# Three of sixteen edge tiles picked by TensorE out of rows loaded in sequence

## The edit

For u = 1, 2 and 3, tile 0 of the group is no longer gathered by GpSimd. SyncE loads 384 consecutive rows of the table (three to a partition) from a start that the sort stage works out for each such tile; VectorE makes three f32 source one-hots for the three tiles at once, once a trip; TensorE picks the rows by three f32 matmuls of 272 columns into one PSUM bank (`fetch`, in the groups u = 0, 1, 2); ScalarE copies them to the row buffer (`move_row`). In VectorE's order the products of group k+2 go from ahead of the messages of k+1 to behind the sums of k. If a tile's edges don't lie within 384 rows, a flag sends the program to its other way of doing the stage.

```diff
 U = 4
 BASE = NB + 1
 assert BASE ** U < 1 << 24
+BY_PE, SPAN = U - 1, 3
+WINDOW = SPAN * P
 BU = 7
 assert NB % BU == 0
 
...
                 step(dve.tensor_copy(r["words"].bitcast(I32), four[:, :, 0]))
                 step(dve.tensor_scalar(lane_room[:, 0:SC], t.keys[at].bitcast(I32), 255, None, ALU.bitwise_and))
                 dve.tensor_copy(gnn_lanes, lane_room[:, 0:SC]).then_inc(lanes_ready, 1)
+                by_pe = t.keys[at].bitcast(I32)[:, 0:SC].rearrange("p (u e) -> p u e", u=U)[:, U - BY_PE:, 0:P]
+                source, number, offset = (ow[n].rearrange("p (t e) -> p t e", t=BY_PE) for n in ("source", "number", "offset"))
+                step(dve.tensor_scalar(source.bitcast(I32), by_pe, 8, 0x1FFF, ALU.arith_shift_right, ALU.bitwise_and))
+                step(dve.tensor_copy(ow["number"], ow["source"].bitcast(I32)))
+                step(dve.tensor_scalar(ow["start"], number[:, :, 0], float(NP - WINDOW), None, ALU.min))
+                step(dve.tensor_copy(ow["start_no"].bitcast(I32), ow["start"]))
+                step(dve.tensor_tensor(offset, number, ow["start"].unsqueeze(2).broadcast_to([P, BY_PE, P]), ALU.subtract))
+                step(dve.tensor_scalar(ow["offset_b"].bitcast(BF16), ow["offset"], -float(P), None, ALU.add))
+                step(dve.tensor_scalar(ow["number"], ow["number"], float(N), None, ALU.is_lt))
+                step(dve.scalar_tensor_tensor(ow["offset"], ow["offset"], float(WINDOW - 1), ow["number"], ALU.is_gt, ALU.mult))
+                dve.tensor_reduce(ow["beyond"], ow["offset"], AX.X, ALU.max).then_inc(windows_ready, 1)
                 dve.wait_ge(t.moved, t.moves(8, 0) + t.banks)
                 dve.tensor_scalar(t.keys[at].bitcast(I32).rearrange("p (q c) -> p q c", c=t.chunks),
                                   t.keys[1 - at].bitcast(I32).rearrange("p (c q) -> p q c", c=t.chunks),
                                   (1 << 21) - 1, None, ALU.bitwise_and).then_inc(list_ready, 1)
                 dve.wait_ge(list_saved, 16)
                 dve.wait_ge(lanes_saved[GNN], 16)
+                dve.wait_ge(offsets_saved, 16)
+                dve.wait_ge(starts_saved, 16)
+                dve.wait_ge(beyond_saved, 16)
 
             def pair_up():
 
...
 def groups_near(nc, m, g, n, index, lane):
 
 
+
+
+
+
     groups, trips, W = g.s // g.j, g.s // g.j // U, g.wh + 1
     s = region(m.slots, [(f"rows{u}", TG * g.row) for u in range(U)] + [(f"one_hot{u}", TG * P) for u in range(U)]
                + [(f"lanes{u}", TG * P // 2) for u in range(U)] + [(f"one_hot_t{o}", TG * P // 2) for o in range(2)]
                + [("lane_here", 1)] + [(f"index{u}", TG) for u in range(U)] + [(f"z{o}", TG * 2 * H) for o in range(2)])
+    f = region(m.weights[:, 3 * g.s * g.tp:], [(f"window{t}", SPAN * g.row) for t in range(BY_PE)]
+               + [(f"source_one_hot{r}", BY_PE * P) for r in range(SPAN)] + [("offsets", BY_PE * P // 2), ("own", SPAN)])
+    windows = [f[f"window{t}"].rearrange("p (r w) -> p r w", r=SPAN) for t in range(BY_PE)]
+    source_one_hot = [f[f"source_one_hot{r}"].rearrange("p (t e) -> p t e", t=BY_PE) for r in range(SPAN)]
+    offsets = f["offsets"].bitcast(BF16).rearrange("p (t e) -> p t e", t=BY_PE)
+    ps_row = m.four[:, 0:g.row]
     rows = [s[f"rows{u}"].rearrange("p (t w) -> p t w", t=TG) for u in range(U)]
     one_hot = [s[f"one_hot{u}"].rearrange("p (t n) -> p t n", t=TG) for u in range(U)]
     one_hot_t = [s[f"one_hot_t{o}"].bitcast(BF16).rearrange("p (t n) -> p t n", t=TG) for o in range(2)]
...
     def block_of(word, u, j):
         return word // BASE ** ((u * g.j + j) % U) % BASE
 
+    def by_pool(u):
+
+        return range(int(u >= U - BY_PE), TG)
+
     def pool(eng):
         def gather(i, u, more):
             eng.wait_ge(indexed, i * U + u + 1)
...
             if not isinstance(i, int) or i:
                 eng.wait_ge(summed, (i - 1) * U + u + 1)
                 alone(eng)
-            for t in range(TG):
+            for t in by_pool(u):
                 eng.indirect_dma_start(out=rows[u][:, t, :], out_offset=None, in_=m.table[g],
                                        in_offset=bass.IndirectOffsetOnAxis(ap=slot_index[u][:, t:t + 1], axis=0)
                                        ).then_inc(gathered[u], 16)
...
                 eng.wait_ge(one_hot_t_ready, k - U + 1)
             eng.dma_start(lanes_at[u], m.lanes[g][bass.ds(k * TG, TG), :].unsqueeze(0).broadcast_to([P, TG, P])
                           ).then_inc(lanes_in[u], 16)
+            if u == 0 and (not isinstance(i, int) or i):
+                fetch_offsets(i)
+            if u < BY_PE and (not isinstance(i, int) or i):
+                fetch_window(i, u)
+
+        def fetch_offsets(i):
+            if not isinstance(i, int) or i:
+                eng.wait_ge(source_ready, i)
+            eng.dma_start(offsets, m.offsets[bass.ds(i, 1), :].rearrange("o (t e) -> o t e", t=BY_PE).broadcast_to([P, BY_PE, P])
+                          ).then_inc(offsets_in, 16)
+
+        def fetch_window(i, t):
+            if not isinstance(i, int) or i:
+                eng.wait_ge(fetched, (i - 1) * BY_PE + t + 1)
+                alone(eng)
+            start = eng.value_load(m.start_of[0:1, bass.ds(i * BY_PE + t, 1)], min_val=0, max_val=NP - WINDOW)
+            eng.dma_start(windows[t], m.table[g][bass.ds(start, WINDOW), :].rearrange("(p r) w -> p r w", r=SPAN)
+                          ).then_inc(windows_in[t], 16)
+
+        fetch_offsets(0)
+        for t in range(BY_PE):
+            fetch_window(0, t)
         loop(eng, lanes, peel_first=True)
 
     def act(eng):
...
             eng.copy(slot_index[u], index[:, bass.ds((i * U + u) * TG, TG)]).then_inc(indexed, 1)
 
         def group(i, u, more):
-            k = i * U + u
+            if u >= U - BY_PE:
+                move_row(i, u)
             if more(U):
-                eng.wait_ge(gathered[u], i * (16 * TG) + 16 * TG)
+                eng.wait_ge(gathered[u], (i + 1) * (16 * len(by_pool(u))))
                 alone(eng)
                 indices(i + 1, u)
+
+        def move_row(i, u):
+            eng.wait_ge(fetched, i * BY_PE + u - (U - BY_PE) + 1)
+            if not isinstance(i, int) or i:
+                eng.wait_ge(summed, (i - 1) * U + u + 1)
+            eng.copy(rows[u][:, 0, :], ps_row).then_inc(moved, 1)
+
         for u in range(U):
             indices(0, u)
         eng.wait_ge(n("decoded"), 2)
-        loop(eng, group)
+        loop(eng, group, peel_first=True)
 
     def dve(eng):
         def one_hots(k, u, arrivals):
...
             eng.wait_ge(lanes_in[u], arrivals * 16)
             eng.tensor_scalar(one_hot_t[u % 2], lanes_at[u], s["lane_here"], None, ALU.is_equal).then_inc(one_hot_t_ready, 1)
 
+        def source_one_hots(i):
+
+            if not isinstance(i, int) or i:
+                eng.wait_ge(fetched, i * BY_PE)
+            eng.wait_ge(offsets_in, i * 16 + 16)
+            for r in range(SPAN):
+                ins = eng.tensor_scalar(source_one_hot[r], offsets, f["own"][:, r:r + 1], None, ALU.is_equal)
+            ins.then_inc(source_ready, 1)
+
         def products(k, u, arrivals):
 
             o = u % 2
             eng.wait_ge(terms_at_edges, k + 1)
-            eng.wait_ge(gathered[u], arrivals * (16 * TG))
+            if u >= U - BY_PE:
+                eng.wait_ge(moved, (arrivals - 1) * BY_PE + u - (U - BY_PE) + 1)
+            eng.wait_ge(gathered[u], arrivals * (16 * len(by_pool(u))))
             eng.tensor_tensor(z3[o], rows[u][:, :, g.acc + H:], ps_e[o], ALU.mult).then_inc(z_ready, 1)
 
         def messages(k, u):
...
             word = next_word(eng, i, u, word)
             if more(3):
                 one_hots(k + 3, (u + 3) % U, i + 1 + (u + 3) // U)
+            if more(1):
+                messages(k + 1, (u + 1) % U)
+            if u == 0 and more(U):
+                source_one_hots(i + 1)
+            add(k, u, word)
             if more(2):
                 products(k + 2, (u + 2) % U, i + 1 + (u + 2) // U)
-            if more(1):
-                messages(k + 1, (u + 1) % U)
-            add(k, u, word)
 
         word = None
         step = Steps(eng, start_step)
         step(eng.tensor_copy(lanes_of_block, m.iota_n[:, :]))
         step(eng.tensor_scalar(s["lane_here"], m.before[:, 0:1], -1.0, None, ALU.mult))
+        step(eng.tensor_scalar(f["own"], m.iota_n[:, 0:SPAN], -float(P), None, ALU.add))
+        for _ in range(SPAN):
+            step(eng.tensor_scalar(f["own"], f["own"], s["lane_here"], None, ALU.add))
+        source_one_hots(0)
         one_hots(0, 0, 1)
         one_hots(1, 1, 1)
         products(0, 0, 1)
...
                                             start=c == 0, stop=c == 2)
             last.then_inc(terms_at_edges, 1)
 
+        def fetch(i, t):
+
+            eng.wait_ge(source_ready, i + 1)
+            eng.wait_ge(windows_in[t], i * 16 + 16)
+            if not isinstance(i, int) or i or t:
```

(32 more changed lines are left out.)

## The computation

```python
idx_i, idx_j = (edge_index[0], edge_index[1])        # 206250 edges with the loops
Wh = (h @ W.T + b).reshape(N, HEADS, HEAD_DIM)       # N 6250, 4 heads of 64
alpha_src = jnp.einsum('nhd,hd->nh', Wh, a_src)
alpha_dst = jnp.einsum('nhd,hd->nh', Wh, a_dst)
e = jax.nn.leaky_relu(alpha_src[idx_i] + alpha_dst[idx_j], NEG_SLOPE)
m = jax.ops.segment_max(e, idx_i, num_segments=N)
ex = jnp.exp(e - m[idx_i])
denom = jax.ops.segment_sum(ex, idx_i, num_segments=N)
att = ex / denom[idx_i]
out = jax.ops.segment_sum(att[:, :, None] * Wh[idx_j], idx_i, num_segments=N)
```

## Baseline

| what | value |
|---|---|
| time, median of 3 runs | 4401.25 us (4398.54 to 4407.85) |
| time of the profiled execution | 4397.02 us |
| span of the profile | 4395.2 us |
| busy: PE, DVE, POOL, ACT | 3383.9, 2845.0, 2434.6, 635.8 us |
| gathers of the stage (POOL), count and busy | 1712, 1621.4 us |
| mean DMA traffic | 102 GB/s |

### Its profile

One profiled execution on the slowest core, in us unless ns is written; L12 is line 12 of the kernel. 1 busy time (PEld: TensorE's weight loads), 2 busy tenths in 40 slices (PEclk: granted clock), 3 DMA queues, 4 the chain that ended last, 5 costly groups with the idle time before them and its releaser, 6 DMA issues. The chain is left out here.

```text
span 4395.2 us, 73299 instructions
## 1 busy us (share of the span) xinstructions
PE 3383.9 (77%) x18914; PEld 2487.2 (57%) x18915; DVE 2845.0 (65%) x6621; ACT 635.8 (14%) x1929; POOL 2434.6 (55%) x2585
## 2 busy tenths in 40 slices
PE   3987847557777777777777777776579999999994
PEld 2766635335555555555555555554557777777773
DVE  8988897766666666666666666665645445455547
ACT  5433302100000000000000000000611111111112
POOL 0000000067777777777777777775067777777770
PEclk7988878767777777787787777776589999999977
DMA  3101111155555555454554555557133333333337
GB/s 118 58 32 34 55 60 39 39 125 137 138 138 137 138 138 137 138 137 137 138 136 138 138 137 137 138 136 95 44 58 68 62 63 67 62 64 68 63 56 294
DMA packets 297457, 450.16 MB, mean 102 GB/s; under 512 B 71286, under 2 KB 227403, under 8 KB 297180
## 3 DMA queue, kind: packets, MB, share of 16 engines
q0 software_dynamic: 109600, 253.07, 25.3%
q1 hardware_dynamic: 159362, 165.71, 12.8%
q10 hardware_dynamic: 28346, 29.75, 2.3%
HBM read 392.75 MB, written 55.55 MB: 102 GB/s over the span
## 5 line engine op out<-in xcount | busy, mean ns | idle before, releaser
L1535 POOL DMA_INDIRECT slots<-gnn_table,slots x1712 | 1621.4, 947 | 577.5 <-issue 501.3
L1640 PE MATMUL bank<-slots 128*128 128x260 f32 x3424 | 1253.7, 530 | 2.3 <-DVE slots L1589 2.3
L1337 POOL DMA_INDIRECT slots<-ffn_table,slots x848 | 801.4, 945 | 430.0 <-issue 239.5
L1640 PEld LDWEIGHTS bank<-slots 128*128 128x128 f32 x3424 | 854.3, 261 | 169.8 <-DVE slots L1589 3.4
L1632 PE MATMUL four_banks<-terms,slots 128*128 x5136 | 419.7, 173 | 587.6 <-DVE slots L1589 545.4
L1632 PEld LDWEIGHTS four_banks<-terms,slots 128*128 128x128 bf16 x5136 | 313.4, 99 | 893.3 <-issue 821.6
L1589 DVE TENSOR_TENSOR slots<-slots,four_banks 128x1040 f32<-128x1040 f32 x428 | 529.3, 1237 | 14.7
L1597 DVE TENSOR_TENSOR acc<-acc,bank 128x260 f32 x856 | 361.9, 423 | 161.6 <-DVE acc L1597 112.3
L487 POOL DMA_INDIRECT acc<-ffn_ranked,slots x9 | 8.7, 967 | 772.8 <-DMA ffn_ranked<-acc 770.3
L1568 DVE TENSOR_TENSOR slots<-four_banks,weights 128x512 f32<-128x512 f32 x428 | 294.1, 687 | 141.5 <-issue 141.5
L1551 ACT COPY slots<-weights 128x4 int32 (+1 forms) x428 | 83.3, 195 | 2079.6 <-DMA slots<-gnn_table,slots 2050.5
(11 more groups left out here) (341 smaller groups left out, 3451.7 us busy)
## 6 DMA issues: line engine op xcount, KB each, us to landing
slots<-gnn_lanes SPq DMA_DIRECT2D x428, 128.0 KB, 3.2
slots<-gnn_table,slots POOLq DMA_INDIRECT x1712
slots<-ffn_lanes SPq DMA_DIRECT2D x212, 128.0 KB
expert_rows<-slots SPq DMA_DIRECT2D x48, 512.0 KB
wide<-expert_rows SPq DMA_DIRECT2D x8, 2048.0 KB, 14.7
slots<-ffn_table,slots POOLq DMA_INDIRECT x848
slots<-phi_q ACTq DMA_DIRECT2D x9, 1024.0 KB
weights<-expert_rows SPq DMA_DIRECT2D x4, 2048.0 KB, 21.6
```

The costliest lines, as they stand in the source:

```text
L1337: eng.indirect_dma_start(out=rows[u][:, t, :], out_offset=None, in_=m.table[g], in_offset=bass.IndirectOffsetOnAxis(ap=slot_index[u][:, t: ...
L1535: eng.indirect_dma_start(out=rows[u][:, t, :], out_offset=None, in_=m.table[g], in_offset=bass.IndirectOffsetOnAxis(ap=slot_index[u][:, t: ...
L1640: last = nc.tensor.matmul(ps_sum[u % 2][t // g.tp], one_hot[u][:, t, :], rows[u][:, t, 0:g.acc], start=t % g.tp == 0, stop=t % g.tp == g.t ...
```

## Expected

GpSimd bounds the kernel before at 20.0 us a trip; after, three fetch groups (13.8 us quick, 3 x 5.0 at 0.90) plus 5.1 us give 19.4, saving 64 us, with about 12 us for the sort: 4350 us, between 4245 and 4480.

## Measured

Run time went down by 6.8%.

| kernel | median of the runs, us | ratio to before, 95% interval |
|---|---|---|
| before | 4400.96 | |
| after | 4104.64 (4093.23 to 4112.50) | 0.9323 [0.9302, 0.9344] |

The kernel is 296 us faster. The profiled execution of after took 4112.50 us with a span of 4110.7 us, so the two spans differ by 4395.2 - 4110.7 = 284.5 us. The first gather of the stage starts at 892.3 us before and at 898.0 us after, the last at 3056.3 us and at 2760.7 us. The walk over the edges thus went from 2164.0 to 1862.7 us, 301 us less; 6 us came in ahead of it and 11 us behind it; what the 11 us are the runs don't show.

A forecast was written before the change was run, and what follows sets the result against it.

The forecast's parts named there:

- TensorE's three groups with fetches: TensorE's part of a trip after the change: 3 x 4.6 = 13.8 us quick, 3 x 5.0 at clock 0.90.
- What bounds the kernel before: GpSimd's gathers in the edge walk: sixteen make a trip of 20.0 us, with 107 trips.
- the 400 us: Saving if GpSimd alone set the trip with three fewer gathers, 16.3 us; named but not expected.
- a new cycle: From the trip's third fetch through VectorE's source one-hots and queued work to TensorE's next trip: about 5.1 us.
- the trip from VectorE's side: VectorE's work: 3.2 us a group, 3.9 with gaps, and some 1.2 us of source one-hots.
- The clock as the way to the other side: TensorE's stalls hold its clock near 0.85: trip 20.8 us, kernel 4500 us; slower had chance 0.32.
- The sort's added steps: Some ten steps and three saves in the sort, about 12 us on VectorE's path.
- The order of VectorE's work: VectorE's new order adds a cycle: source one-hots only after the third fetch, other work behind; no separate gain given.

## Review

### Why the prediction was wrong

The direction was right: faster. The size was not: 4350 us was forecast, with 4245 at the lowest, and 4105 was measured. The step that failed is the time of TensorE's three groups with fetches, set at 13.8 to 15.0 us a trip and measured at 11.9.

**What bounds the kernel before: right.** A trip is one pass of the loop over four groups of four edge tiles. The prediction let GpSimd set it: a gather every 1.25 us, and sixteen make 20.0 us. With the three gathers given back to GpSimd and all the rest of the change kept, the kernel took 4428 us (one run), nothing gained, while TensorE's granted clock was 0.89 instead of 0.76. With the three gathers left out and no fetch in their place, so that three tiles keep old rows, it took 4030 us, beside 4400 us of before. So the main cause of the 296 us is the three gathers that GpSimd is spared in each trip: with VectorE's new order and no fetch they bring 4400 - 4030 = 370 us, near the 400 us that the prediction named and then did not expect. The way in which the three tiles come instead gives 4105 - 4030 = 75 us of that back.

The Trainium skill, DMA: Bandwidth & Descriptors, in the section SWDGE vs HWDGE vs iDMA, says that the descriptors of a DMA issued from GpSimd are computed by software on that engine, and those of one from SyncE by hardware. The traces fit that: a gather of 128 rows keeps GpSimd busy for 946 ns before, and SyncE issues a load of 384 rows (408 KB) in 0.33 us after.

**That a new cycle gives some of it back: right, and its part on VectorE was sized right.** The prediction put about 5.1 us between the trip's third fetch and TensorE's next trip, since VectorE builds the source one-hots, by which TensorE picks rows, only then, and its adds, products, one-hots and messages stand behind. The trace of after shows 4.95 us. With the source one-hots built in the first trip alone, and the later loads of their offsets left out, so that later picks are of wrong rows, the kernel took 4022 us, 83 us less than after, at 16.3 us a trip, which is GpSimd's 1.25 us a gather. The one-hots, with their wait and their loads, are what after still pays; no run divides the 83 us among the three.

**The term that failed: three groups with fetches at 4.6 to 5.0 us each, a trip of 18.9 to 20.2 us, 19.4 taken.** In the trace of after three such groups take 11.9 us, from the first terms at 2003.92 us to the end of the third fetch at 2015.86 us, not 13.8 to 15.0; that is also the median of the 57 whole trips from 1500 to 2500 us. Two things were mis-sized. First, the durations of terms, sums and fetch were added up, 0.94 + 2.00 + 1.6, which is 4.54 and was rounded up to 4.6. In the stream they overlap: the first group of the trip shows 0.99, 2.00 and 1.54 us, 4.53 in sum, but the next group's terms start 4.21, 4.04 and 3.96 us after those of the last. Second, the clock was taken down to 0.90, from another stage; here it is 0.97 on average and 1.00 in this trip. With 11.9 + 4.95 the trip comes to 16.9 us; the mean, by 760 gathers in 1000 us, is 17.1 us. So the saving is 2.9 us a trip and not 0.6, and 107 x 2.9 = 310 us and not 64.

**What the sum overlooked.** The prediction's own figures also gave the trip from VectorE's side: 4 x 3.2 + 1.2 = 14.0 us of work, and about 3 us of its own gaps. VectorE after is busy 13.8 us a trip (809 us of 1000), idle 2.9 us in its own program, between its two adds of a group, ahead of its one-hots and in short gaps, and waits for TensorE 0.4 us. So its own program is 16.7 of the 17.1 us, and TensorE, which the prediction took for the engine whose speed decides, waits for VectorE 124 us in 1000. The path through both engines is only 0.2 us longer in most trips, and no run shows which of the two would hold the trip if the other were relieved: building the one-hots once shortens both.

**The clock as the way to the other side: didn't come.** TensorE's stall once a trip was feared to hold the clock near 0.85. The stalls came, about 1.9 us each, and the clock stayed at 0.97, with TensorE 87% busy around them. They were not without cost: in 15 of the 57 trips the first sums behind the stall took 3.3 to 3.8 us instead of 2.00, and these trips lasted 17.6 us or more instead of 16.7 to 17.0. The Trainium skill, TensorE: Matmul & The Clock Gate, in "Loop structure matters more than you think", says that the loop nest decides whether the matmuls stay warm. The traces agree: the clock is 0.76 before, where TensorE waits for VectorE 186 times in 200 groups, and 0.97 after, where it waits for long about once in four groups.

**The sort's added steps: sized at 12 us, they cost about 6.** The stage's first gather starts at 898.0 us instead of 892.3.

**The order of VectorE's work** stood in the prediction as what adds the cycle, with no gain of its own. Put alone into the kernel before it took 4401 us beside 4408. With the fetches it is worth 60 to 64 us: with the old order kept they took 4169 us, and GpSimd waited 97 us of 1000 for row buffers instead of 61.

### What to carry to other kernels

When an engine at the limit is relieved, sum up, for each other engine, its own work and its own gaps over one trip; the largest of these sums is a floor under the new trip, and here it was 16.7 of 17.1 us. A chain across two engines that comes out well above the floor, as 18.9 to 20.2 us did, is worth a second look for parts that overlap. Durations of matmul groups taken one by one overstate a dense stream: take the distance between starts from a stretch where they follow closely. An order that moves waits about without any gain while one engine is the limit may be what lets the gain through once that engine has slack.

### What the runs showed that was not expected

TensorE's granted clock differed from kernel to kernel. It was 0.76 before at 75% busy, 0.87 with thirteen gathers and no fetch at 76% busy, 0.89 with sixteen gathers and the fetches at 82%, 0.97 in after at 87%. The same busy share of some 75% thus came with two different clocks, so the share alone doesn't tell it.

The DMA queues took 215 GB/s instead of 137, at a busy share of 0.74, and a gather cost GpSimd 957 ns instead of 946. With the same traffic but the one-hots built once the mean was 947 ns, so the traffic doesn't explain the 11 ns; what does is open.
